# Folding the opening loads and the lambda arithmetic into the first attention stage of a four-part transformer kernel

## What was changed

The opening stage is removed. The attention stage of layer 0 takes its work over: wq and the first x columns are loaded in four pairs of pieces, one semaphore each; wk, wv and the second x chunk follow, then the eight lambda vectors, eight norm-weight columns and two scale arrays, then x chunks 2 and 3. The splits go piece by piece, wq and x in turn, and the first unit waits for each pair of splits on its own. The lambda products, their exponentials and the two factors stand after all splits and ahead of the units in the programs of VectorE and ScalarE. GpSimd makes the identity at the stage's start. The small tiles lie in the room of `mean_sq`.

```diff
@@ -271,7 +271,7 @@
 
 
 def attention_phase(nc, L, xT, q_parts_d, k_parts_d, v_sb, attn_area, w_first, neg_lambda, C, early_q, early_k, mean_sq, wo, norm_w,
-                    loads, w_d=None, x_stage=None, xT_d=None, more_prob=()):
+                    loads, w_d=None, x_stage=None, xT_d=None, more_prob=(), opening=None):
 
 
 
@@ -322,6 +322,9 @@
         w_in = x_in = 3 * [None]
         if first_load:
             w_in, x_in = [None, sem("w_in1"), sem("w_in2")], [None] + [sem(f"x_in{c}") for c in range(1, NCH)]
+            first_in = [sem(f"first_in{i}") for i in range(KD)]
+            lambdas_in, small_in = sem("lambdas_in"), sem("small_in")
+            blank, products, exps = sem("blank"), sem("products"), sem("exps")
             pool_hi, pool_lo = sem("pool_hi"), sem("pool_lo")
         split_hi, split_lo = sem("split_hi"), sem("split_lo")
         qk_done, v_done, v_kept = sem("qk_done"), sem("v_done"), sem("v_kept")
@@ -343,12 +346,15 @@
         wo_stage, wo_split = wo
         block = ctx.enter_context(nc.Block())
 
-        jobs = [(staged[0][:, i, :], w[0][:, i, :], None) for i in range(KD)]
         if first_load:
-            jobs += [(x_stage[:, i, 0:CH], xT[:, i, 0:CH], None) for i in range(KD)]
+            jobs = [job for i in range(KD) for job in ((staged[0][:, i, :], w[0][:, i, :], (first_in[i], 32)),
+                                                       (x_stage[:, i, 0:CH], xT[:, i, 0:CH], None))]
+        else:
+            jobs = [(staged[0][:, i, :], w[0][:, i, :], None) for i in range(KD)]
         qk_jobs = len(jobs)
-        jobs += [(staged[1][:, i, :], w[1][:, i, :], w_in[1]) for i in range(KD)]
-        jobs += [(staged[2][:, i, :], w[2][:, i, :], w_in[2]) for i in range(KD)]
+        all_ready = 4 if first_load else 3
+        jobs += [(staged[1][:, i, :], w[1][:, i, :], (w_in[1], 16)) for i in range(KD)]
+        jobs += [(staged[2][:, i, :], w[2][:, i, :], (w_in[2], 16)) for i in range(KD)]
 
         def pair_index(n, s):
 
@@ -379,7 +385,7 @@
                 i = slot(p)
                 if p == 0:
                     wait_stored(MT + 2)
-                    sp.wait_ge(ready, 3)
+                    sp.wait_ge(ready, all_ready)
                 elif p > PAIR_RING:
                     sp.wait_ge(scored, (p - PAIR_RING + 1) * 4 * S)
                 else:
@@ -412,6 +418,21 @@
             def load_w(i):
                 sp.dma_start(staged[i], w_d[i].rearrange("(k p) n -> p k n", p=P)).then_inc(w_in[i], 16)
 
+            def load_first(i):
+                sp.dma_start(staged[0][:, i, :], w_d[0].rearrange("(k p) n -> p k n", p=P)[:, i, :]
+                             ).then_inc(first_in[i], 16)
+                sp.dma_start(x_stage[:, i, 0:CH], xT_d.rearrange("(k p) n -> p k n", p=P)[:, i, 0:CH]
+                             ).then_inc(first_in[i], 16)
+
+            def load_small():
+                for l in range(2):
+                    for e in range(2):
+                        for f in range(2):
+                            sp.dma_start(opening.vec[:, l, e, f, :], opening.lambdas[l][2 * e + f].partition_broadcast(P)
+                                         ).then_inc(lambdas_in, 16)
+                for dst, src in opening.loads:
+                    sp.dma_start(dst, src).then_inc(small_in, 16)
+
             def load_x(c):
                 cols = slice(c * CH, (c + 1) * CH)
                 sp.dma_start(x_stage[:, :, cols], xT_d.rearrange("(k p) n -> p k n", p=P)[:, :, cols]
@@ -431,9 +452,13 @@
                     sp.wait_ge(stored[r], 16 * PARTS * len(range(r, units, PART_BUFFERS)))
 
             if first_load:
+                for i in range(KD):
+                    load_first(i)
                 load_w(1)
                 load_w(2)
-                for c in range(1, NCH):
+                load_x(1)
+                load_small()
+                for c in range(2, NCH):
                     load_x(c)
             for what, *at in L.items:
                 if what == "unit":
@@ -456,9 +481,17 @@
                 if n >= 4 and n % 2 == 0 and n // 2 - 1 + PAIR_RING < PAIRS:
                     load(n // 2 - 1 + PAIR_RING)
             sp.wait_ge(shift_in, 64 * HEADS)
+            if first_load:
+                sp.wait_ge(small_in, 16 * len(opening.loads))
 
         @block.gpsimd
         def _(pool):
+            if first_load:
+                pool.memset(C.ident[:, :], 0.0).then_inc(blank, 1)
+                pool.memset(C.eps[:, :], EPS).then_inc(blank, 1)
+                pool.wait_ge(blank, 2)
+                pool.affine_select(out=C.ident[:, :], in_=C.ident[:, :], compare_op=ALU.not_equal, fill=1.0, base=0,
+                                   pattern=[[-1, P]], channel_multiplier=1).then_inc(ready, 1)
             pool.memset(ones_rows[:, :].bitcast(F32), 1.0).then_inc(ready, 1)
             if L.causal:
                 pool.memset(mask[:, :], 0.0).then_inc(mask_made, 1)
@@ -480,6 +513,7 @@
                 if step > 0:
                     pool.wait_ge(wo_ready, step)
                 elif loads:
+                    pool.wait_ge(small_in, 16 * len(opening.loads))
                     pool.wait_ge(loaded, 16 * len(loads))
                     pool.wait_ge(summed, HEADS // 2 * L.rounds)
                 if what == 0:
@@ -497,6 +531,8 @@
                     prepare_wo(step)
             def finish(n):
 
+                if n == 0:
+                    pool.wait_ge(products, 4)
                 pool.wait_ge(out_recip, n + 1)
                 pool.tensor_scalar(recip[:, :, 2:4, :], recip[:, :, 2:4, :], neg_lambda, None, ALU.mult).then_inc(out_kept, 1)
                 pool.wait_ge(turn_copied, 2 * (n + 1))
@@ -669,8 +705,18 @@
                 elif ahead:
                     pe.wait_ge(v_kept, ahead[1] + 1)
 
+            def first_unit():
+
+                for i in range(KD):
+                    pe.wait_ge(split_lo, 2 * (i + 1))
+                    done = product(pe, p_work[:, L.work_at["unit", 0], :], [(w[0][:, i, 0:P], xT[:, i, 0:CH])],
+                                   start=i == 0, stop=i == KD - 1)
+                done.then_inc(qk_done, 1)
+
             def unit(u):
                 c, m = L.tile[u]
+                if u == 0 and first_load:
+                    return first_unit()
                 if u == 0:
                     pe.wait_ge(split_lo, qk_jobs)
                 if first_load and c and m == 0:
@@ -690,7 +736,7 @@
                 product(pe, p_work[:, L.work_at["values", t], 0:L.v_dims],
                         [(xT[:, i, t * P:(t + 1) * P], w[2][:, i, :]) for i in range(KD)]).then_inc(v_done, 1)
 
-            pe.wait_ge(ready, 3)
+            pe.wait_ge(ready, all_ready)
             for what, *at in L.items:
                 if what == "unit":
                     unit(*at)
@@ -771,9 +817,12 @@
                                scale=HD ** -0.5).then_inc(exped, 1)
 
             for i, (src, to, came) in enumerate(jobs):
-                if came:
-                    act.wait_ge(came, 16)
+                if came and first_load:
+                    act.wait_ge(*came)
                 act.activation(to.hi, src, ACT.Copy).then_inc(split_hi, 1)
+            if first_load:
+                act.wait_ge(products, 2)
+                act.activation(opening.lam[:, :, :], opening.dots[:, :, :], ACT.Exp).then_inc(exps, 1)
             for what, *at in L.items:
                 if what == "unit":
                     u = at[0]
@@ -888,10 +937,21 @@
             dve.memset(ones[:, :], 1.0).then_inc(ready, 1)
 
             dve.memset(maxima[:, :, :, :], -3e38).then_inc(ready, 1)
-            dve.wait_ge(ready, 3)
+            dve.wait_ge(ready, all_ready)
             for i, (src, to, _) in enumerate(jobs):
                 dve.wait_ge(split_hi, i + 1)
                 dve.tensor_tensor(to.lo, src, to.hi, ALU.subtract).then_inc(split_lo, 1)
+            if first_load:
+                dve.wait_ge(lambdas_in, 16 * 8)
+                dve.tensor_tensor(opening.prod[:, :, :, :], opening.vec[:, :, :, 0, :], opening.vec[:, :, :, 1, :], ALU.mult
+                                  ).then_inc(products, 1)
+                dve.wait_ge(products, 1)
+                dve.tensor_reduce(opening.dots[:, :, :], opening.prod[:, :, :, :], AX.X, ALU.add).then_inc(products, 1)
+                dve.wait_ge(exps, 1)
+                for l in range(2):
+
+                    dve.scalar_tensor_tensor(out=opening.neg_lambda[l][:, :], in0=opening.lam[:, l, 1:2], scalar=-LAMBDA_INIT,
+                                             in1=opening.lam[:, l, 0:1], op0=ALU.add, op1=ALU.subtract).then_inc(products, 1)
             for what, *at in L.items:
                 if what == "unit":
                     u = at[0]
@@ -1481,56 +1541,14 @@
     pass
 
 
-def setup_phase(nc, C, lambdas, neg_lambda, norm_ws, norm_w, loads):
-
-    with ExitStack() as ctx:
-        sb = lambda n, s, d: ctx.enter_context(nc.sbuf_tensor(f"set_{n}", s, d))
```

(70 more changed lines are left out.)

## The program it belongs to

```
# x [2, 1024, 512] float32; wq, wk, wv, wo [512, 512]; 16 heads of 2 x 16
q = (x @ wq.T).reshape(b, t, 16, 2, 16)      # k likewise with wk
v = (x @ wv.T).reshape(b, t, 16, 32)
attn1 = softmax(q1 @ k1.T / 4) @ v           # q1, k1: first halves
attn2 = softmax(q2 @ k2.T / 4) @ v           # q2, k2: second halves
lambda_full = exp(sum(lambda_q1 * lambda_k1)) - exp(sum(lambda_q2 * lambda_k2)) + LAMBDA_INIT
attn = attn1 - lambda_full * attn2           # then an RMS norm per head, * subln_w, * (1 - LAMBDA_INIT)
x = layernorm(x + attn @ wo.T)
x = layernorm(x + gated_ffn(x))              # int32 weights, dequantized with gate, up and down scales
x = layernorm(x + causal_grouped_attn(x))    # its own lambdas and ln_w
x = layernorm(x + x @ (w * scale).T + bias)
```

## The kernel as it stood

| what | value |
|---|---|
| time, median of 3 runs | 2339.46 us (2334.36 to 2339.69) |
| span of the profiled execution | 2343.7 us |
| TensorE matmuls busy | 2244.7 us (96% of the span) |
| VectorE, ScalarE, GpSimd busy | 68%, 53%, 40% |
| TensorE busy in the first of 40 slices (58.6 us each) | 6 tenths |
| TensorE's longest wait within the first 150 us | 19.7 us, for the splits of x |

### Profiler output for the unedited kernel

The page is one execution under the profiler, slowest core; times in us unless marked ns, Lnnn a source line. Parts: engine busy times, 40 slices in busy tenths (PEclk is TensorE's granted clock), DMA queues, the critical chain, the costliest instruction groups (busy, mean ns, idle before and its releaser), DMA issues. The chain is left out here.

```text
span 2343.7 us, 42028 instructions
## 1 busy us (share of the span) xinstructions
PE 2244.7 (96%) x14576; PEld 1296.7 (55%) x14576; DVE 1588.8 (68%) x3629; ACT 1241.6 (53%) x2486; POOL 930.8 (40%) x767
## 2 busy tenths in 40 slices
PE   6898999999999999799999999978999999999989
PEld 5673333333333333578888888857644444444377
DVE  2246899999999995454444443462489898988567
ACT  3115787878787878342222212251266666767644
POOL 4005888888999999520000000001012121211152
PEclk9999999999999999899999999989799999999999
DMA  5654232223222100220000000004613221230011
GB/s 199 153 146 56 67 45 29 29 40 45 29 29 39 19 2 2 68 72 21 8 27 27 27 27 27 1 1 125 142 19 43 43 40 26 43 44 2 2 45 55
DMA packets 58905, 109.00 MB, mean 47 GB/s; under 512 B 11932, under 2 KB 23196, under 8 KB 58712
## 3 DMA queue, kind: packets, MB, share of 16 engines
q1 hardware_dynamic: 57864, 103.39, 21.4%
q0 software_dynamic: 848, 3.15, 0.4%
HBM read 73.75 MB, written 31.46 MB: 45 GB/s over the span
## 5 line engine op out<-in xcount | busy, mean ns | idle before, releaser
L834 DVE TENSOR_REDUCE l_maxima<-l_p_ring 128x1 f32<-128x512 f32 x1280 | 814.0, 685 | 94.4 <-PE l_p_ring L568 76.9
L770 ACT ACTIVATE l_w_hi_prob<-l_p_work 128x512 f32<-128x512 f32 (+3 forms) x1280 | 600.2, 535 | 217.6 <-PE l_p_work L590 212.0
L568 PE MATMUL l_p_ring<-xT_all 48*128 48x512 f32 (+3 forms) x1680 | 489.9, 419 | 0.0
L590 PE MATMUL l_p_work<-xT_all 50*128 50x512 f32 (+3 forms) x1680 | 471.2, 417 | 0.0
L568 PEld LDWEIGHTS l_p_ring<-xT_all 48*128 48x128 f32 x1680 | 243.2, 185 | 334.3 <-DVE l_maxima L834 205.5
L522 POOL TENSOR_TENSOR l_part<-l_w_hi_prob,l_w_hi_prob 128x1024 f32<-128x1024 f32 x128 | 304.2, 2378 | 191.3 <-ACT l_w_hi_prob L770 151.9
L536 POOL TENSOR_SCALAR_AFFINE_SELECT l_w_hi_prob<-l_w_hi_prob 128x256 f32<-128x256 f32 x256 | 105.7, 419 | 520.8 <-ACT l_w_hi_prob L770 520.8
L522 POOL TENSOR_TENSOR l_part<-x_prob,x_prob 128x1024 f32<-128x1024 f32 x128 | 301.9, 2380 | 19.7 <-ACT x_prob L770 19.4
L590 PEld LDWEIGHTS l_p_work<-xT_all 50*128 50x128 f32 x1680 | 234.8, 185 | 129.9 <-ACT l_w_hi_prob L770 85.5
L770 ACT ACTIVATE x_prob<-l_p_work 128x512 f32<-128x512 f32 x512 | 275.3, 601 | 49.9 <-PE l_p_work L590 49.8
L610 PE MATMUL l_p_work<-l_w_hi_prob,v_all 128*32 128x512 f32 (+3 forms) x1536 | 301.2, 497 | 0.3 <-ACT l_w_hi_sums L723 0.2
(11 more groups left out here) (169 smaller groups left out, 3697.9 us busy)
## 6 DMA issues: line engine op xcount, KB each, us to landing
xT_all<-q_parts SPq DMA_DIRECT2D x180, 128.0 KB
q_parts<-l_part SPq DMA_DIRECT2D x64, 256.0 KB
xT_all<-k_parts SPq DMA_DIRECT2D x90, 128.0 KB
k_parts<-l_part SPq DMA_DIRECT2D x40, 256.0 KB
xT_all<-k_parts SPq DMA_DIRECT2D x90, 64.0 KB
x<-in_x_T SPq DMA_DIRECT2D x4, 1024.0 KB, 11.1
ffn_w<-in_L_ffn_gate_w_T SPq DMA_DIRECT2D x8, 512.0 KB, 3.6
ffn_w<-in_L_ffn_up_w_T SPq DMA_DIRECT2D x8, 512.0 KB, 4.9
```

What stands on the lines that cost most here:

```text
L568: filling = pe.matmul(p_ring[:, L.bank_at["maxima", n, u, sub] % L.ring, 0:keys], q[i][rows, n % 2, qt * P:(qt + 1) * P], k[i][rows, L.k_h ...
L590: pe.matmul(p_score[:, at % SCORE_BANKS, off:CH], k[i][rows, L.k_head(n), kt * P:(kt + 1) * P], q[i][rows, n % 2, qc * CH + off:(qc + 1) * ...
L770: act.activation(prob[step % L.prob_ring][:, sub, off:CH], p_score[:, at % SCORE_BANKS, off:CH], ACT.Exp, scale=HD ** -0.5).then_inc(exped, 1)
L834: dve.tensor_reduce(to, scores, AX.X, ALU.max).then_inc(freed, 1)
```

## Measured

The edit hardly moved the run time (-0.31%).

| | before | after |
|---|---|---|
| median | 2343.83 us (20 runs, 2331.39 to 2347.20) | 2336.01 us (20 runs, 2325.13 to 2339.94) |
| span of the profiled execution | 2343.7 us | 2328.6 us |
| ratio after / before | | 0.9969, 95% interval 0.9960 to 0.9978 |

The ratio is a gain of 7.3 us of 2343.8 (5.2 to 9.4). It was forecast as 12 us, from a kernel before at 2339.5; its twenty runs put that kernel at 2343.8, 4.4 us above the median of its first three. The two profiled executions differ by 15.1 us, twice the measured gain, so they must be read by place. Units are counted from 0, and the first chunk has units 0 to 7, then four v tiles; unit 8 is the first of the second chunk.

A forecast was written before the change was run, and what follows sets the result against it. TensorE was taken to run without stopping once started, so only the head before the first products counted: unit 1 ends 12 us earlier, 2339.5 − 12 = 2327.5 us, range 2322 to 2333.

The forecast's parts named there:

- the last quarter lands at about 8.5: Kernel head: the last quarter of wq and first x columns lands at about 8.5 us, since the same 2 MB come first.
- unit 0 ends at 11.5 and unit 1 near 15, 12 us earlier: First chunk: copies and subtraction give 10.3, three products end unit 0 at 11.5; unit 1 ended at 27.16 before.
- 3.0 in the forecast: Last quarter to unit 0's end: two 0.55 us copies, one 0.69 us subtraction, three products of 0.4 us each.
- the allowed 2.73 to 4.7: Unit 1's duration in us, allowed because unit 1 rather than unit 0 was taken to pay TensorE's slow start.
- I find nothing downstream tied to the clock on the wall, so all of it reaches the end: After unit 1: the whole 12 us lead is kept to the kernel's end, 2339.5 − 12 = 2327.5 us.
- what the small loads cost: Unit 4 waiting for unit 0's bank, held until the lambdas land: 0 to 3 us; bank emptied about 19.5, wanted near 20.5.
- The lambdas were expected at 16 to 17 us: Small loads queued behind 5 MB at some 380 GB/s: the lambdas land near 16 to 17 us.

## Looking back

### Why the prediction was right in kind and wrong in size

The direction was right, and so was its main part: the first products no longer wait for an opening stage. The forecast was 2327.5 us with a range of 2322 to 2333; the median was 2336.0, with a gain of 7.3 us (interval 5.2 to 9.4) instead of 12. Below, units are counted from 0, and the lead of a kernel at a unit is how much earlier that unit's products start than in the kernel before.

**The cause of the gain.** The opening stage held the splits back until 13.67 us although the first operands had drained by about 8.5. Folded into the attention stage, but with both first operands still whole transfers, splitting began at 9.54 us, unit 1's products started 8.19 us ahead of the kernel before, and those 8.19 stood unchanged 30 us later at unit 8; this kernel's ratio was 0.9975 (0.9965 to 0.9985), a gain of 3.5 to 8.2 us. The changed kernel, which also loads in pieces, was ahead there by 9.11 and 7.77 us in two executions, with a gain of 5.2 to 9.4. So the folding is all, or nearly all, that lasts.

**Failed step: "the last quarter lands at about 8.5", so unit 0 ends at 11.5 and unit 1 near 15, 12 us earlier.** This term was mis-sized. The last pair of pieces began to be split between 9.8 and 11.0 us in the six executions with pieces (9.78 and 10.99 in the changed kernel); the 8.5 had been read from the drain of two whole transfers with nothing large behind them, and with the two whole transfers ahead of wk, wv and x chunk 1 the split began at 9.54. From that split to the end of unit 0 it took 3.2 and 3.5 us, against 3.0 in the forecast, and unit 1 took 2.72 and 4.17, both near the allowed 2.73 to 4.7. So unit 1 ended at 15.7 in one execution and 18.6 in the other, a lead of 11.25 and 8.36 us at unit 2; over the six executions with pieces it was 8.4 to 11.3, and 2 us short of 12 on average. That one execution came near 12 is owed to an early landing and an early end of the slow start. Products of 512 columns stand 0.43 us apart at first, which is 1.2 columns per ns, the lower level of TensorE's clock (1.2 GHz), and 0.23 later, near the upper (2.4 GHz). The profile's granted clock is 1.00 in both stretches, so it is the spacing that shows the level. The Trainium skill, "TensorE: Matmul & The Clock Gate", section "Part 1: The HAM clock gate (the "warmup" mystery)", says that the number of slow products at the start varies from run to run; the two executions agree, with the pace changing in unit 0 in one and in unit 1 in the other.

**Failed step: "I find nothing downstream tied to the clock on the wall, so all of it reaches the end".** Two things downstream are tied to the loads and not to TensorE, and up to unit 8 the changed kernel lost 2.1 us of its lead in one execution and 0.6 in the other.

The first is the lambda arithmetic. The prediction saw it and allowed 0 to 3 us for what the small loads cost, which held, but the sum took the whole 12 and nothing off. The lambdas were expected at 16 to 17 us; VectorE could begin on them at 19.4 to 20.5. Issuing the eight loads alone took the sync engine from 6.65 to 14.2 us, one of them 2.42 us. ScalarE and VectorE waited for them before emptying the first bank, and TensorE stood 1.55 us in one execution and under 0.1 in the other, which came to that point 3 us later. With the arithmetic moved behind the first chunk's units, nothing was lost there.

The second is the landing of the first store, which the prediction did not see. After the change, x chunks 2 and 3 (2 MB) are issued at 18.9 us behind 18 small loads and ahead of the first store, at 22.75. Three part buffers and four banks turn with the stores, so unit 3, which uses the first buffer again, was copied out at 29.93 and 31.28 us in two executions of the changed kernel and at 30.85 with the lambda arithmetic away, where it waited 10.03 us for this, however early its products were done. In the changed kernel this cost only 0.3 and 0.4 us, at unit 7 and the v tile behind it; with the lambda wait removed it cost more, and 9.66 us at units 2 to 6 still fell to 8.20 at unit 8, which lies between the changed kernel's 9.11 and 7.77. With the two chunks issued behind the store of unit 3, the wait at these places was gone (a lead of 9.03 stayed 9.03), but unit 7's copy was held instead: TensorE lost 6.9 us (5.2 standing, 1.7 on products that were 0.43 us apart again behind the wait), and the total equalled the kernel before (ratio 1.0000). So what the pieces brought beyond the folding, 3.1 and 1.6 us of lead at unit 1 in the two executions of the changed kernel, was lost in the first mostly to the lambda wait and in the second mostly to the slow start; at unit 8 it was 0.9 and −0.4.

**The base.** Of the 8.5 us between 2327.5 and 2336.0, 4.3 are the base: three runs had a median of 2339.5, twenty a median of 2343.8. Counted as a gain, the range allowed 6.5 to 17.5 us, and 7.3 lies inside it; it is the base that put the time above 2333. The other 4.2 are gain that did not come. In the profiled execution 0.8 of it was missing at unit 2 and 2.1 went in the waits; in the repeated one, 3.6 and 0.6. The medians cannot be split further.

**What the profiled pair would have misled to.** The profiled executions differ by 15.1 us: 9.11 at unit 8, 5.9 more at the end. Of those, 5.1 came between 1610 and 1726 us, in code that the change does not touch, and they were absent when the changed kernel was profiled again (its lead fell by 1.1 there). Between 1640 and 1740 us the granted clock was 0.95 in the first execution and 0.90 in the second, 0.88 in the kernel before. What decides which execution gets which stayed open; no run was made for it.

### What to carry to other kernels

When a serial opening is removed, the lead is not simply passed on: follow it to the first buffer that is recycled by a transfer, and see what that transfer now queues behind. Here folding the loads in was worth 8 us of lead, and loading in pieces at most 1 us more, since what the earlier operands brought went to the slow start and to waits for banks. Arithmetic that nothing needs soon (here on the lambdas) can stand behind the first banks: with it moved, the wait at unit 4 was gone, though another wait then took 1.5 us. Issuing the small loads themselves behind the first stores may do more; no run tried it. Large chunks in a queue shared with stores delay whichever store comes next: of the two places tried for x chunks 2 and 3, the one ahead of the first store held unit 3's copy and the one behind the fourth store held unit 7's. And an effect of 0.3% is not to be read from the spans of one pair of executions, nor from three runs of the base.

### What was unexpected of the hardware

Short VectorE instructions waited for GpSimd. A product of 128 x 64 took 0.92 and 1.01 us with GpSimd's 128 x 512 subtraction beside it, and 0.23 with GpSimd held back; the two factors of one element per row took 1.32 and 1.34 us together against 0.23. With the loads whole, the product ran beside a GpSimd copy and took 0.22, and only the factors, beside a subtraction, were stretched (1.34). The Trainium skill, "GPSIMD Engine Reference", section "1. Specifications", states contention with VectorE instructions that have two SBUF inputs, and both of these have two; the trace agrees. VectorE's subtractions out of PSUM, with one input in PSUM, were not stretched: three took 1.87 us beside GpSimd, so they started 0.6 us apart, as VectorE's splits did in the kernel before while GpSimd stood still (four in 2.50).

The same eight loads of 8 KB took longer to issue from the sync engine: 0.42 to 0.63 us each in the old opening, with 2 MB ahead of them, and 0.43 to 2.42 us in the new one, with 5 MB ahead. That the queue's load is the reason was not tested. And cutting 2 MB into eight pieces did not bring the last of it sooner: it was there at 9.8 to 11.0 us, against 9.54 for the two whole transfers.
